# Keys, queries and some down products as three single passes over high and low parts

**Profiler page.** How to read it: one execution, slowest core, us unless ns; L and a number is a source line. 1 busy time by engine, 2 the same in 40 slices (tenths; PEclk the granted TensorE clock), 3 DMA queues, 4 the chain that set the end, 5 groups by cost and what they waited for, 6 DMA issues and landing times.

```text
span 2246.3 us, 27647 instructions
## 1 busy us (share of the span) xinstructions
PE 1982.6 (88%) x8784; PEld 917.8 (41%) x8784; DVE 1551.6 (69%) x2352; ACT 1631.4 (73%) x1718; POOL 686.3 (31%) x572
## 2 busy tenths in 40 slices
PE   6778989888898887777899998998998998999999
PEld 2223434333343333323344444444444444444456
DVE  5666676676666666767778778777777787786443
ACT  4456666666666664787888888897888888888932
POOL 1203233323333231121333233232331433333335
PEclk8669999999999998889999999999999999999999
DMA  4212243424243332021253443453452643444656
GB/s 133 77 64 73 79 121 93 126 84 126 88 119 109 105 95 61 29 84 34 85 175 117 132 150 119 126 184 91 141 170 80 178 126 118 153 125 137 191 163 205
DMA packets 153486, 262.04 MB, mean 117 GB/s; under 512 B 14912, under 2 KB 48576, under 8 KB 153344
## 3 DMA queue, kind: packets, MB, share of 16 engines
q1 hardware_dynamic: 152048, 259.07, 37.6%
q10 hardware_dynamic: 1296, 1.20, 0.2%
HBM read 241.73 MB, written 21.89 MB: 117 GB/s over the span
## 4 chain that ended last, share of the span: by engine, by line
PE 59%; DVE 19%; ACT 12%; issue 7%; DMA 2%; POOL 1%; DVEq 0%; ACTq 0%; SPq 0%; POOLq 0%
PE ps L915 14%; PE ps L905 8%; DVE mx L1215 7%; PE ps L842 6%; PE ps L813 6%; PE ps L907 6%; PE ps L906 6%; PE ps L781 4%; DVE sil L1299 4%; ACT pr L1011 3%; ACT pr L1017 2%; ACT sil L1079 2%; PE ps L826 2%; DVE pr L1244 1%; ACT pr L1035 1%
## 5 line engine op out<-in xcount | busy, mean ns | idle before, releaser
L1215 DVE TENSOR_REDUCE mx<-ps 128x2 f32<-128x1024 f32 x512 | 625.0, 1222 | 196.4 <-PE ps L813 192.8
L688 POOL TENSOR_TENSOR sil<-sil,wbr 128x512 f32<-128x512 f32 x384 | 485.4, 1285 | 587.4 <-ACT sil L1079 381.6
L905 PE MATMUL ps<-hhi,wl 128*128 128x512 f32 x832 | 488.8, 588 | 46.9 <-DVE kst L1196 19.4
L915 PE MATMUL ps<-sil,wl 128*128 128x512 f32 x832 | 455.7, 630 | 21.4 <-DVE sil L1299 17.5
L1299 DVE TENSOR_TENSOR sil<-sil,ps 128x512 f32<-128x512 f32 x416 | 284.8, 685 | 178.0 <-PE ps L907 169.7
L1009 ACT ACTIVATE pr<-ps 128x1024 f32<-128x1024 f32 x256 | 261.9, 1023 | 179.2 <-PE ps L819 176.0
L1079 ACT ACTIVATE sil<-ps 128x512 f32<-128x512 f32 x416 | 248.0, 598 | 175.9 <-PE ps L907 170.4
L813 PE MATMUL ps<-kst,qst 32*128 32x512 f32 x1024 | 269.6, 521 | 114.6 <-DVE mx L1215 47.3
L907 PE MATMUL ps<-hhi,wl 128*128 128x512 f32 x832 | 332.1, 399 | 0.0
L906 PE MATMUL ps<-hlo,wl 128*128 128x512 f32 x832 | 331.8, 399 | 0.0
L1244 DVE SCALAR_TENSOR_TENSOR pr<-pr,ps 128x1024 f32<-128x1024 f32 x256 | 310.5, 1213 | 30.5 <-ACT pr L1011 30.1
(11 more groups left out here) (163 smaller groups left out, 1675.7 us busy)
## 6 DMA issues: line engine op xcount, KB each, us to landing
wl<-wsc SPq DMA_DIRECT2D x416, 320.0 KB, 3.0
wbr<-w_rows SPq DMA_DIRECT2D x320, 256.0 KB, 3.8
wsc<-sil SPq DMA_DIRECT2D x52, 256.0 KB, 3.4
sil<-in_ffg SPq DMA_DIRECT2D x13, 256.0 KB, 3.2
wsc<-in_ffd SPq DMA_DIRECT2D x13, 256.0 KB, 3.8
sil<-in_ffu SPq DMA_DIRECT2D x13, 256.0 KB, 3.8
pr<-in_xT SPq DMA_DIRECT2D x8, 256.0 KB, 2.7
xa<-in_xT SPq DMA_DIRECT2D x8, 256.0 KB, 3.3
```

Source lines behind the costliest of these rows:

```text
L688: nc.gpsimd.tensor_tensor(v, v, wbr[:, e % WBR, :], ALU.mult).then_inc(S["t_r"], 1)
L905: mm(m, w[0], hhi[:, p % 2, :], start=True, stop=False)
L915: mm(ps[:, B_ACC, :], wl[:, n % RING, 4, :].bitcast(F32), sil[:, sil_slot(n), :], start=(c == 0), stop=(c == CHUNKS[layer(p)] - 1)).then_i ...
L1215: ve.tensor_reduce(mx[:, n // PAIRS % 2, q, j:j + 2], ps[:, score_bank(n):score_bank(n) + 2, :], AX.X, ALU.max).then_inc(S["s_red"], 1)
```

**Old kernel.**

| | us |
|---|---|
| time, median of 3 runs | 2244.83 (2241.26 to 2248.65) |
| the profiled execution: time, span | 2248.06, 2246.3 |
| PE, ACT, DVE, POOL busy (page, part 1) | 1982.6, 1631.4, 1551.6, 686.3 |
| L915 down products, 416 calls | busy 455.7, idle before 21.4 |
| L813 scores, 512 steps | busy 269.6, idle before 114.6 |
| share of the chain that ended last | PE 59%, DVE 19%, ACT 12%, issue 7% |

**Task.**

```python
h = _layernorm(x) * (1 + ca) + sa
x = x + ga * attention(h)        # 16 heads of 8; softmax in layer 0, stablemax3 in layer 1
h = _layernorm(x) * (1 + cb) + sb
x = x + gb * experts(h)          # layer 0: 8 experts, top 2; layer 1: 32 experts, top 4, and a shared one
# attention: q, k, v = h @ Wqkv; softmax(q k^T * scale) v; @ Wproj
# an expert: (silu(h @ gate) * (h @ up)) @ down, times the token's routing weight
```

**Modification.** The keys' and queries' products, all 36 down products of the last phase, and those of every third chunk of phases 8 to 14 (12 of 36) are computed as three float32r passes, as gate and up are. The parts they need: of the weights for keys and queries, made by Pool at the start and again for layer 1; of h, the high part on ACT and the low part on Pool, once a phase; of the down weights of layer 1, made by Pool with the pieces (27 pieces of layer 1 instead of 18); of the hidden values, on Pool in phases 8 to 14, and in the last phase the high part on ACT and the low part on DVE. A parted chunk's weights are six blocks of 64 KB instead of five. Layer 1's ring of hidden values has 12 places instead of 13. The planned times are set anew.

```diff
-SIL0, SIL1 = 6, 13
+SIL0, SIL1 = 6, 12
 RING = 10
+HIR = 4
+PARTS, EVERY = 2, 3
-PIECES = [(l, m, c) for l in range(2) for c in range(0, CHUNKS[l], PIECE) for m in range(2)]
+PIECES = [(l, m, c) for l in range(2) for c in range(0, CHUNKS[l], PIECE) for m in range(2 + l)]
+def parted(n):
+    p, c = chunk_of(n)
+    return p == PHASES - 1 or p >= NB and c % EVERY == EVERY - 1
...
+            if parted(n):
+                put(up + 1.7, "part_hi", n)
+                put(up + z["part"], "part_lo", n)
...
+                    first, parts = (1, 6) if parted(n) else (0, 5)
+                    sp.dma_start(wl[:, n % RING, 0:parts, :].bitcast(F32),
+                                 wsc[c + CHUNKS[0] * layer(p), :, first:first + parts, :]).then_inc(wl_in[n % RING], 16)
...
+                elif kind == "a_lo":
+                    pool.wait_ge(S["a_hi"], n + 1)
+                    nc.gpsimd.tensor_tensor(alo[:, :], h_of(n), ahi[:, :].bitcast(F32), ALU.subtract)\
+                        .then_inc(S["a_lo"], 1)
+                elif kind == "part_hi" and n < LAST:
+                    i = parted_chunks(n)
+                    pool.wait_ge(S["h_r"], n + 1)
+                    if i >= PARTS:
+                        pool.wait_ge(S["dn"], PARTED[i - PARTS] + 1)
+                    nc.gpsimd.tensor_copy(high(n), sil[:, sil_slot(n), :]).then_inc(S["x_hi"], 1)
+                elif kind == "part_lo" and n < LAST:
+                    pool.wait_ge(S["x_hi"], parted_chunks(n) + 1)
+                    nc.gpsimd.tensor_tensor(low(n), sil[:, sil_slot(n), :], high(n).bitcast(F32), ALU.subtract)\
+                        .then_inc(S["x_lo"], 1)
...
-                    mm(m, aw[:, c:c + P], h_of(p), start=True, stop=True).then_inc(S[kind], 1)
+                    w = awh[:, c:c + P], awl[:, c:c + P]
+                    mm(m, w[0], ahi[:, :], start=True, stop=False)
+                    mm(m, w[1], ahi[:, :], start=False, stop=False)
+                    mm(m, w[0], alo[:, :], start=False, stop=True).then_inc(S[kind], 1)
...
-                    wait(pe, "h_r", n + 1)
+                    if parted(n):
+                        pe.wait_ge(S["x_lo"], parted_chunks(n) + 1)
+                    else:
+                        pe.wait_ge(S["h_r"], n + 1)
...
+                    if parted(n):
+                        mm(acc, wl[:, n % RING, 4, :], high(n), start=(c == 0), stop=False)
+                        mm(acc, wl[:, n % RING, 5, :], low(n), start=False, stop=False)
+                        last = mm(acc, wl[:, n % RING, 5, :], high(n), start=False, stop=end)
+                    else:
+                        last = mm(acc, wl[:, n % RING, 0, :].bitcast(F32), sil[:, sil_slot(n), :], start=(c == 0), stop=end)
...
+                elif kind == "a_hi":
...
+                    nc.scalar.activation(ahi[:, :], h_of(n), ACT.Copy).then_inc(S["a_hi"], 1)
...
+                elif kind == "part_hi" and n >= LAST:
+                    act.wait_ge(S["h_r"], n + 1)
+                    act.wait_ge(S["st_mm"], PAIRS * GROUPS)
+                    wait(act, "dn", n - HIR + 1)
+                    nc.scalar.activation(hi[:, n % HIR, :], sil[:, sil_slot(n), :], ACT.Copy).then_inc(S["x_hi"], 1)
...
+                elif kind == "part_lo" and n >= LAST:
+                    dve.wait_ge(S["x_hi"], parted_chunks(n) + 1)
+                    v = sil[:, sil_slot(n), :]
+                    ve.tensor_tensor(lo[:, n % HIR, :], v, high(n).bitcast(F32), ALU.subtract)\
+                        .then_inc(S["x_lo"], 1)
```

More of the change, by code:

```diff
@@ L58 @@
 PIECE = 4
-PIECES = [(l, m, c) for l in range(2) for c in range(0, CHUNKS[l], PIECE) for m in range(2)]
+PIECES = [(l, m, c) for l in range(2) for c in range(0, CHUNKS[l], PIECE) for m in range(2 + l)]
+PIECES0 = 2 * CHUNKS[0] // PIECE
 def layer(p):
@@ L121, in sil_free, with parted_chunks @@
     return 0 if i < SIL1 - SIL0 else max(n - SIL1 + 1, NB * CHUNKS[0])
+PARTED = [n for n in range(chunk0(PHASES)) if parted(n)]
+def parted_chunks(n):
+    return sum(1 for x in PARTED if x < n)
 LEN0, LEN1, GAP, LENT = 23.28, 34.8, 27.0, 22.0
@@ L133, in window @@
     return LEN0 * HALF + GAP + LEN1 * (GROUPS + 1 - HALF) + 8.0 + LENT * (w - GROUPS - 1), LENT
-PLAN = [{"k": -0.62, "q": -0.474, "set0": 0.24, "set1": 0.332, "set2": 0.424, "set3": 0.498, "set4": 0.601,
+PLAN = [{"k": -0.581, "q": -0.474, "set0": 0.225, "set1": 0.332, "set2": 0.424, "set3": 0.498, "set4": 0.601,
          "set5": 0.7, "set6": 0.792, "set7": 0.887, "shift": 0.84, "pv": 3.421, "out": 1.112, "out_tr": 0.647,
[L140 to L143, removed]
+         "v": 0.062, "a_tr": 0.2, "proj": 0.3, "mean": 0.433, "var": 0.586, "route": 0.754,
+         "route_exp2": 1.202, "route5": 1.29, "w_tr": 1.376, "gate": 0.01, "gate_step": 0.039, "up": 0.6,
+         "up_step": 0.182, "weigh": 3.0, "down": 3.001, "late": 0.0, "part": 2.8},
+        {"k": -0.607, "q": -0.488, "set0": -0.4, "set1": -0.285, "set2": -0.17, "set3": -0.033, "set4": 0.075,
+         "set5": 0.185, "set6": 0.3, "set7": 0.415, "shift": 2.857, "ln": 0.493, "ln_step": 0.128, "pv": 5.071,
+         "out": 0.963, "out_tr": 0.9, "v": 0.244, "a_tr": 0.103, "proj": 0.124, "mean": 0.317, "var": 0.47,
+         "route": 0.593, "route5": 0.896, "w_tr": 1.248, "mean0": -3.675, "var0": -3.312, "gate": 0.01,
+         "gate_step": 0.038, "up": 0.356, "up_step": 0.064, "weigh": 1.162, "down": 4.208, "late": 0.023,
+         "part": 2.95},
+        {"score": 0.008, "score_step": 0.134},
+        {"gate": 0.252, "gate_step": 0.042, "up": 0.635, "up_step": 0.128, "weigh": 2.271, "down": 2.969,
+         "late": 0.0, "part": 2.8},
+        {"gate": 0.049, "gate_step": 0.111, "up": 0.208, "up_step": 0.112, "weigh": 6.0, "down": 5.0,
+         "late": 0.0, "part": 2.6},
+        {"k": -0.607, "q": -0.472, "set0": -0.4, "set1": -0.285, "set2": -0.17, "set3": -0.045, "set4": 0.075,
@@ L144 @@
          "set5": 0.185, "set6": 0.3, "set7": 0.415, "shift": 2.7, "ln": 0.493, "ln_step": 0.128, "pv": 4.8,
          "out": 0.963, "out_tr": 0.9, "v": 0.204, "a_tr": 0.103, "proj": 0.124, "mean": 0.317, "var": 0.5,
[L146 to L156, removed]
+         "route": 0.685, "route5": 0.954, "w_tr": 1.042}]
@@ L222, in program @@
     for n, (l, m, c) in enumerate(PIECES):
-        t = -50 + 12.0 * n if l == 0 else window(6)[0] + 30.0 * (n - 8)
+        t = -50 + 12.0 * n if l == 0 else window(6)[0] + 20.0 * (n - PIECES0)
         put(t, "piece_load", n)
@@ L326, in program @@
         put(a + 1.6, "norm0", p)
+    put(-61.4, "aw_part", 0)
+    put(-61.2, "aw_part", 1)
     a = window(HALF - 1 - LEAD)[0] + LEN0 * max(PLAN[0]["k"], PLAN[0]["q"]) + 1.5
@@ L329, in program @@
     put(a + 4, "aw_scale", 0)
+    put(a + 4.1, "aw_part", 2)
+    put(a + 4.2, "aw_part", 3)
+    put(-60.4, "a_hi", 0)
+    put(-60.0, "a_lo", 0)
+    for p in range(1, PHASES):
+        z = plan(p)
+        w, d = window(NG * p - LEAD)
+        u, e = window(NG * p - LEAD - 1)
+        a = u + e * max(plan(p - 1)["k"], plan(p - 1)["q"]) + 2.0
+        k = w + d * min(z["k"], z["q"])
+        if p == NB:
+            a = max(a, window(28)[0] + 15.6)
+        elif p > NB:
+            a = max(a, window(NG * p)[0] + d * PLAN[1]["var0"] + 3.6)
+        put(a, "a_hi", p)
+        put(max(a + 0.7, min(a + 0.35 * e, k - 2.5)), "a_lo", p)
     for p in range(PHASES):
@@ L370 @@
                 "var1": ("rstd1", "norm1", "h_hi", "h_lo"), "route_mm": ("route1",), "w_tr": ("w_copy", "w_store"),
-                "gate": ("silu",), "up": ("hidden", "down")}
+                "gate": ("silu",), "up": ("hidden", "part_hi", "part_lo", "down")}
 def settle(at):
@@ L384, in settle @@
             for name in (kind,) + SHARED_BANKS[kind]:
-                at[name, n] += late
+                if (name, n) in at:
+                    at[name, n] += late
             todo.append((at[kind, n], kind, n))
@@ L424, in sem @@
             return ctx.enter_context(nc.semaphore(name))
-        NCH = chunk0(PHASES)
         w_rows = nc.dram_tensor("w_rows", [PHASES, max(EXPERTS), TOK], F32, kind="Internal").ap()
         x1T = nc.dram_tensor("x1T", [NB, P, TOK], F32, kind="Internal").ap()
-        wsc = nc.dram_tensor("wsc", [sum(CHUNKS), P, 5, P], F32, kind="Internal").ap()
+        wsc = nc.dram_tensor("wsc", [sum(CHUNKS), P, 7, P], F32, kind="Internal").ap()
         ffw = [(ffg, ffu, ffd0), (ffg1, ffu1, ffd1)]
@@ L440, in bass_adaln_two_layers_kernel @@
         aw = sb("aw", [P, A_O])
+        awh = sb("awh", [P, A_V], F32R)
+        awl = sb("awl", [P, A_V], F32R)
+        ahi = sb("ahi", [P, TOK], F32R)
+        alo = sb("alo", [P, TOK], F32R)
         wo = sb("wo", [P, 2, P])
@@ L466, in bass_adaln_two_layers_kernel @@
         sil = sb("sil", [P, SIL1, TOK])
-        wl = sb("wl", [P, RING, 5, P], F32R)
+        wl = sb("wl", [P, RING, 6, P], F32R)
         pr = sb("pr", [P, PR1, HG, TOK])
@@ L482, in bass_adaln_two_layers_kernel @@
         kst = sb("kst", [P, STACKS, TOK], F32R)
```

(73 more changed lines are left out.)

**After the run.** The kernel now needs 1.1% more time.

The changed kernel takes 2268.59 us, median of 4 runs (2263.20 to 2273.59), against 2245.41 us before, measured beside it (2241.26 to 2248.65): 1.011 of the time, 95% interval 1.0089 to 1.013, so 23 us slower. The profiled execution took 2265.01 us, its span is 2263.0.

A forecast was written before the change was run, and what follows sets the result against it. TensorE was taken to bound the kernel where the change acts; 25 + 6 - 1.4 - 3 - 2 - 2 = 23 us less gave 2222 us, 8 times in 10 between 2203 and 2244.

The forecast's parts named there:

- Pool gains 84 pairs of 1.9 us, 160 us ... all in idle time: Pool, middle down products of layer 1: 84 cast-and-subtraction pairs of 1.9 us, 160 us of added work, all in idle time.
- 2 us for what queues behind a pair: Pool's queue: a weighing or shift that queues behind a pair of part steps costs perhaps 2 us in all.
- The way in which it could end slower: Pool's in-order queue holds shifts and weighings behind waiting parts: 84 chunks lose 0.5 us each, 2264 us; slower at all 0.10.
- The price of a product: TensorE: a full-precision down product takes 0.86 us, three passes 0.69, so 0.17 us less per product.
- 6 us less 1.4 at the end: Last batch, TensorE without gaps: 36 x 0.17 = 6 us gained, less 1.4 for the last product's copy and subtraction.
- 70% of 14.3, 10.0: Middle down products: 70% of their saving kept, as of the 36 us outside the last batch, since TensorE waits at places.
- 70% for keys and queries: 128 key and query products: 70% of their saving kept, part of the 25 us taken from 36 outside the last batch.
- some 5 at the start and the layer's change: First keys wait for parts made on Pool and those of h: some 3 us at the start, 2 at the layer's change.

**Why the prediction was wrong.**

It forecast 2222 us and faster; the kernel takes 2268.59 and is slower.

**The main cause.** Pool's 84 pairs of part steps in phases 8 to 14, a cast and a subtraction for each middle down product, cost more than all the passes give. With the pairs made but the products full and waiting for none of them the kernel took 2270.73 us, with neither pairs nor middle passes 2242.24: 28.5 us. With the 84 products in three passes and only two sets of parts made, with which all 84 multiply, it took 2231.58: 12 us less than before, which is what the change would be worth if the parts cost nothing. Used and waited for, they cost 2268.59 - 2231.58 = 37.0.

**The step that failed** is "Pool gains 84 pairs of 1.9 us, 160 us ... all in idle time", with 2 us for what queues behind a pair: it cost 28.5 us, 28.5 / 84 = 0.34 us a chunk. Pool was indeed idle for two thirds of the time, and it still is for more than half; but it stands between other engines. A cast whose hidden value is not there yet stops Pool's queue, for 437 us in all, and what stands behind it slides to a later place. In the mean over phases 9 to 14 a weighing started 8.9 us after ScalarE had its value ready without the pairs, and 12.3 us after it with them.

**What the sum had not at all** is that Pool's steps lengthen VectorE's, and by the waits in the traces this is the larger part of the loss. In phase 12 two weighings, ready at 1455.69 and 1456.39 us, started at 1466.92 behind a cast that had waited 8.94 us, and so ran beside VectorE's small steps of the shift; the first of these took 0.94 us instead of 0.17, and TensorE waited 1.63 us instead of 0.17 for the step behind them. In the last batch's routing, which nothing covers, the four comparisons took 0.90 us before (L1344, first line) and 2.37 in the changed kernel (L1458):

```profile
2155.76 0.90 DVE L1344 TENSOR_TENSOR eq<-cst,topf 128x128 f32<-128x128 f32 x4
```

```profile
2174.69 2.37 DVE L1458 TENSOR_TENSOR eq<-cst,topf 128x128 f32<-128x128 f32 x4
...
2174.84 0.61 POOL L734 CAST hi<-sil 128x512 fp32r<-128x512 f32 x1 [2.23 <-DVE sil L1408]
2175.53 1.39 POOL L737 TENSOR_TENSOR lo<-sil,hi 128x512 fp32r<-128x512 f32 x1
```

From the end of the residual's addition to the routing weights that batch needs 20.9 us without the middle parts and 26.1 with the parts made but unused. In phases 9 to 14 the durations of VectorE's instructions, the same ones, add up to 129.1 us a phase without the middle parts and to 132.8 with them unused, while the phase goes from 155.14 to 158.68. In the same stretch, 21 us longer with the parts, TensorE's waits for VectorE grow by 15.2 us, its waits for Pool are nothing in both, and VectorE's waits for late weighings grow from nothing to 2.0 us. TensorE's own instructions, the same ones, are busy for 5.3 us more. From phase 15 to the end, 8 us longer, steps of Pool that come late do count: VectorE waits 7.2 us for weighings instead of 0.6. How the 28.5 us divide to the last microsecond is open: with the parts cut in four slices and unused, VectorE's waits for weighings rose to 12.3 us in phases 9 to 14, and the kernel took the same 2270.85 us.

**The way in which it could end slower** was named: Pool's queue, in order, holds shifts and weighings behind parts that wait for their products, 0.5 us a chunk, 2264 us. Being slower at all had a chance of 0.10. The weighings were indeed held, behind casts that waited for their hidden values. But that 2264 lies so near to 2268.59 is luck in good part: the 0.5 us was read from nothing, and hardly anyone waited for the held weighings in phases 9 to 14; they cost time because they ran beside VectorE's short steps. What stands behind a pair in Pool's order, and what VectorE does beside it, was not read from the trace.

**The price of a product was right, a little low.** Forecast were 0.86 us for a full product and 0.69 for three passes, 0.17 less. In the last batch a chunk went from 2.24 to 2.04 us, 0.20 less. The forecast gain there, 6 us less 1.4 at the end, 4.6, came as 5.2 between two kernels of the same planned order that differ in these passes alone (87.5 and 82.3 us for the batch's own stretch), and as 5.7 from the kernel before to the changed one (87.5 and 81.8). The 84 middle products gave 10.7 us, with the two sets of parts, where 70% of 14.3, 10.0, were forecast.

**70% for keys and queries, 15 us less some 5 at the start and the layer's change, was wrong.** With them alone in passes the kernel took 2242.26 us against 2242.01: nothing. In phases 2 to 6 nothing was gained. Every key product stands between two steps of scores, and the second of them waits for VectorE's maximum. Before, in phase 4, timeline of TensorE:

```profile
447.29 0.49 PE L813 MATMUL ps<-kst,qst 32*128 32x512 f32 x2
...
447.73 1.13 PE L781 MATMUL ps<-pr,aw 128*128 128x512 f32 x2
...
449.11 0.50 PE L813 MATMUL ps<-kst,qst 32*128 32x512 f32 x2 [0.25 <-DVE mx L1215]
```

and after:

```profile
442.40 0.50 PE L899 MATMUL ps<-kst,qst 32*128 32x512 f32 x2
...
442.83 0.50 PE L865 MATMUL ps<-ahi,awh 128*128 128x512 f32 x1
...
444.22 0.50 PE L899 MATMUL ps<-kst,qst 32*128 32x512 f32 x2 [0.42 <-DVE mx L1324]
```

From score step to score step it is 1.82 us both times; the 0.17 us saved turned into wait, 0.25 to 0.42. In phases 0 and 1 the traces do show a gain: 189.3 us for both before, and between 179.3 and 182.8 in the changed kernel and its six variants. What gave it, the passes, the new planned order or the granted clock (0.65 and 0.82 in the two phases before, 0.67 and 0.89 in the changed kernel), was not separated. In layer 1 a phase took 155.40 us instead of 156.35 with keys and queries alone in passes, 0.95 of the 8 x 0.17 = 1.36 us (the planned order changed as well). Start and layer change stand against these gains: the first score maximum starts at 32.9 us in the changed kernel, at 28.5 before, and phases 7 and 8 together take 233.0 us instead of 230.3; where about 3 and 2 us had been forecast. And the trace of the kernel before is of an execution of 2248.06 us, 6 us above that median, so that differences of a few microseconds against it are uncertain.

**The clock.** It does not explain what Pool's pairs cost. Executions in which TensorE's granted clock was 0.952 over the whole span took 2244.24 and 2247.28 us without the middle passes and parts, and 2266.98, 2269.22 and 2272.61 with the parts made but unused. It does have a share in the 23 us between before and after: the changed kernel was granted 0.943 to 0.952, the kernel before 0.951 to 0.963, and within one kernel the executions with the lower clock are mostly the longer ones. At 0.951 and 0.952 the changed kernel took 2265.01 and 2263.20, the one before 2251.84 and 2252.03: 12 us. Whether TensorE's longer waits brought the lower clock is not shown.

**What to carry to other kernels.**

An engine that is idle for two thirds of the time is not free: look, for the place where the new work goes, at what stands behind it in that engine's order and at what runs beside it on the engine that it shares memory access with. A new step should stand in the order where its input is already there: while it waits, everything behind it does. (A later place for the casts was not tried here.) Work on GpSimd belongs beside VectorE steps that read PSUM, not beside short ones with SBUF operands alone on a chain that TensorE waits for. And before a product is made cheaper, look at the next instruction of TensorE: if it already waits for another engine, the gain goes into that wait.

**What the runs showed of the hardware.**

In the changed kernel a comparison of 128x128 with both inputs in SBUF took 0.28 us where no GpSimd instruction ran at its start (19 of 32) and 1.21 in the mean where one did (13 of 32). A VectorE step of 128x16 elements that takes 0.17 us took up to 1.20 us when a GpSimd step of 1.28 us was running. Held were single-source steps (mxb, 168 to 499 ns in the mean; the cast of topf, 0.18 us alone and up to 0.82 beside GpSimd) and two-source ones (eq, 284 to 685 ns). Not every step with SBUF operands alone was: the search for the eight highest (MAX8, 128x32) took 178 ns both with a GpSimd instruction running (29 of 32) and without, and a reciprocal of 128x4 too (15 and 17 of 32). Reductions of PSUM (1221 and 1220 ns) and steps with one operand in PSUM (1213 and 1211 ns for the cubic, L1244 and L1353) were not held. On GpSimd the same 512 columns cost 1.29 us as one subtraction and 4 x 0.46 = 1.85 us as four of 128 columns, as a cast 0.61 and 4 x 0.30 = 1.19 us: a pair goes from 1.90 to 3.04 us, so slices shorten each hold of VectorE and lengthen GpSimd's queue.
